# Attention with exact-shift softmax: row-maximum products over 64 rows instead of 128

## What was changed

The two products of a row-maximum unit read only the 64 rows of their own head, in both operands: the stationary one (128 queries) and the moving one (512 keys). What is summed is rounded queries times rounded keys; the rounded queries times the keys' low parts are no longer in it. The waits for the copied queries and for the keys' low parts go, and the second half of the keys is waited for by its rounded parts.

```diff
--- before.py
+++ after.py
@@ -527,13 +527,11 @@
                 wait(pe, max_done, g * UNITS + u)
                 if u == 0:
                     pe.wait_ge(qk_hi_done, 2 * (4 * p + 2 + 2 * (g % 2)))
-                    pe.wait_ge(copies_in[p % 2 * 4 + 1 + 2 * (g % 2)], 32 * (p // 2 + 1))
-                    pe.wait_ge(qk_lo_done, 2 * (4 * p + 1))
                 if u == 2:
-                    pe.wait_ge(qk_lo_done, 2 * (4 * p + 3))
+                    pe.wait_ge(qk_hi_done, 2 * (4 * p + 3))
                 for i in range(2):
-                    mm = pe.matmul(banks[:, i, :], q[g % Q_SLOTS][:, i, 0, t * P:(t + 1) * P],
-                                   k[p % 2][:, i, 0, h * BANK:(h + 1) * BANK], start=True, stop=True)
+                    mm = pe.matmul(banks[:, i, :], q[g % Q_SLOTS][OWN[i], i, 0, t * P:(t + 1) * P],
+                                   k[p % 2][OWN[i], i, 0, h * BANK:(h + 1) * BANK], start=True, stop=True)
                 mm.then_inc(rows_ready, 1)
 
             def scores(s):
```

## What the kernel has to compute

```python
def _L0_conv_ref(x, Wq, Wk, Wv, Wp):
    HEADS = 12
    B, C, H, W = x.shape            # 8, 768, 32, 32
    ...
    def conv1x1(Wm):
        y = jnp.einsum('oc,bchw->bohw', Wm, x)
        return y.reshape(B, h, dh, N)
    q = conv1x1(Wq); k = conv1x1(Wk); v = conv1x1(Wv)
    scale = 1.0 / jnp.sqrt(jnp.asarray(dh, dtype=x.dtype))
    scores = jnp.einsum('bhdn,bhdm->bhnm', q, k) * scale
    attn = jax.nn.softmax(scores, axis=-1)
    out = jnp.einsum('bhnm,bhdm->bhdn', attn, v)
    out = out.reshape(B, C, H, W)
    return jnp.einsum('oc,bchw->bohw', Wp, out)
...
x = x + _L0_conv_ref(_gn(x), Wq, Wk, Wv, Wp)
```

## Where the time went without the edit

| what | value |
|---|---|
| time, median of 3 runs | 449.06 us (449.02 to 449.53) |
| time of the profiled execution | 449.37 us |
| span of the profiled execution, slowest core | 447.8 us |
| TensorE busy | 428.7 us, 96% |
| VectorE busy | 342.3 us, 76% |
| GpSimd busy | 316.5 us, 71% |
| ScalarE busy | 289.8 us, 65% |
| TensorE's granted clock, mean of the slowest core | 0.999 |

### One profiled run, no edit

How to read it: one execution, slowest core, us unless ns; L and a number is a source line. 1 busy time by engine, 2 the same in 40 slices (tenths; PEclk the granted TensorE clock), 3 DMA queues, 4 the chain that set the end, 5 groups by cost and what they waited for, 6 DMA issues and landing times.

```text
span 447.8 us, 7763 instructions; the slowest of 8 cores (446.2 to 447.8 us)
## 1 busy us (share of the span) xinstructions
PE 428.7 (96%) x1929; PEld 353.3 (79%) x1929; DVE 342.3 (76%) x442; ACT 289.8 (65%) x530; POOL 316.5 (71%) x154
## 2 busy tenths in 40 slices
PE   0799999999999999999999999999999999999997
PEld 0589999977887888878788887878877777877886
DVE  2666333178889999899999999899998989776421
ACT  1676311137987777879778788877888688786000
POOL 0658300027898779999899998998989989687600
PEclk9999999999999999999999999999999999999999
DMA  7574000003121212225422153314343216100655
GB/s 202 191 235 106 1 0 1 0 23 60 33 54 23 48 37 72 43 54 153 130 61 61 38 176 95 85 38 96 116 132 118 70 26 197 41 24 1 206 196 186
DMA packets 29848, 38.40 MB, mean 86 GB/s; under 512 B 15592, under 2 KB 15984, under 8 KB 29808
## 3 DMA queue, kind: packets, MB, share of 16 engines
q1 hardware_dynamic: 29808, 37.93, 30.2%
HBM read 23.66 MB, written 7.91 MB: 70 GB/s over the span
## 4 chain that ended last, share of the span: by engine, by line
PE 87%; issue 3%; DVE 3%; ACT 2%; DMA 2%; POOL 2%; SPq 0%; DVEq 0%; ACTq 0%; POOLq 0%
PE psum L502 22%; PE psum L574 17%; PE psum L557 17%; PE psum L519 11%; PE psum L535 10%; PE psum L589 9%; DMA v<-in_x 2%; POOL p_lo L862 1%; PE psum L714 1%; ACT p_hi L780 1%; ACT p L778 1%; DVE parts L999 1%; DVE half_max L964 0%; DVE v L1018 0%; POOL w_parts L854 0%
## 5 line engine op out<-in xcount | busy, mean ns | idle before, releaser
L862 POOL TENSOR_TENSOR p_lo<-p,p_hi 128x1024 fp32r<-128x1024 f32 x93 | 222.7, 2405 | 34.0 <-ACT p_hi L780 31.1
L778 ACT ACTIVATE p<-psum 128x512 f32<-128x512 f32 x192 | 115.5, 601 | 61.9 <-PE psum L557 61.0
L964 DVE TENSOR_REDUCE half_max<-psum 128x2 f32<-128x1024 f32 x96 | 116.4, 1213 | 35.2 <-PE psum L535 34.1
L999 DVE TRANSPOSE_TENSOR_REDUCE parts<-p 128x32 f32<-128x1024 f32 x96 | 118.8, 1237 | 7.0 <-ACT p L778 4.7
L780 ACT ACTIVATE p_hi<-psum 128x512 fp32r<-128x512 f32 x192 | 116.2, 605 | 0.0
L502 PE MATMUL psum<-xn,w_parts 128*128 128x512 f32 x432 | 111.8, 390 | 0.6 <-POOL w_parts L854 0.5
L557 PE MATMUL psum<-q,k 128*128 128x512 f32 x384 | 105.1, 392 | 0.6 <-ACT p_hi L780 0.5
L502 PEld LDWEIGHTS psum<-xn,w_parts 128*128 128x128 f32 x432 | 80.6, 188 | 18.5 <-issue 1.8
L557 PEld LDWEIGHTS psum<-q,k 128*128 128x128 f32 x384 | 71.0, 188 | 19.1 <-issue 4.9
L574 PE MATMUL psum<-p_lo,v_parts 128*128 128x512 f32 x192 | 63.2, 390 | 0.5 <-POOL p_lo L862 0.5
L574 PE MATMUL psum<-p_hi,v_parts 128*128 128x512 f32 x192 | 63.4, 391 | 0.2 <-DVE v L1018 0.2
(11 more groups left out here) (96 smaller groups left out, 417.3 us busy)
## 6 DMA issues: line engine op xcount, KB each, us to landing
wp_parts<-v SPq DMA_DIRECT2D x12, 384.0 KB, 4.5
raw_weights<-in_wqk SPq DMA_DIRECT2D x10, 384.0 KB, 3.8
v<-in_x SPq DMA_DIRECT2D x6, 512.0 KB, 10.2
k<-k SPq DMA_DIRECT2D x24, 128.0 KB, 2.3
q<-q SPq DMA_DIRECT2D x24, 128.0 KB, 2.3
recip_all<-recip_rows SPq DMA_DIRECT2D x24, 128.0 KB, 3.0
p<-in_x SPq DMA_DIRECT2D x12, 256.0 KB, 4.3
out<-p SPq DMA_DIRECT2D x11, 256.0 KB, 4.2
```

Of the source, the lines that this page charges most:

```text
L778: act.activation(p32[:, s % P_SLOTS, place], psum[:, SCORES + i, :], ACT.Exp, scale=SCALE).then_inc(exp_done, 1)
L862: pool.tensor_tensor(p_lo[:, s % SPLITS, :], p32[:, s % P_SLOTS, :], f32(p_hi[:, s % SPLITS, :]), ALU.subtract).then_inc(p_lo_done, 1)
L964: dve.tensor_reduce(half_max[:, :, t, h], banks, AX.X, ALU.max, negate=True).then_inc(max_done, 1)
L999: dve.tensor_reduce(parts[:, t, :], p32[:, s % P_SLOTS, :].rearrange("p (c j) -> p c j", j=SQUARE), AX.X, ALU.add, apply_transpose=True).t ...
```

## A guess before measuring

The prediction took TensorE to set the pace where the change acts, with VectorE capping the gain from 94 to 370 us; it summed 449.1 - 2 - 8 + about 1 of friction to a stated 442 us, range 434 to 457 us.

## Measured

Slower: a run takes 2.9% more time than it did.

The changed kernel is slower: 462.3 us (461.8 to 462.8) against 449.0 us beside it, ratio 1.0293 with a 95% interval of 1.0281 to 1.0305. That is 13.3 us more. The span of the profiled execution went from 447.8 to 460.3 us (12.5 us). TensorE's clock was granted in full in both. Lines have moved by two: the row-maximum products are now L533, the scores L555, the values L572.

The account below looks back on a forecast made before the run.

Parts of the forecast that it names:

- Two products on different rows run side by side: Row-maximum pairs: 64-row products on different rows and banks overlap, 0.23 us instead of 0.45 us, up to 21.8 us over 96 pairs.
- The handover between full-height and half-height products: Between 128-row and 64-row products, 94 to 370 us: costs part of the gain, leaving likeliest 7 to 8 us.
- the long stage: The stretch from 94 to 370 us with 84 pairs, where 19.1 us would shrink 276 us to 257 us.
- The strongest way to the other side: Array empties at both passages: each pair pays 0.34 us against 0.23 us saved, ending 11 us later, 460 us; slower 0.31.
- The first 9 pairs: Pairs between 48 and 94 us: 2.0 us nearly free gain, since the other engines idle there.
- VectorE, busy for 255 of 276 us, caps the gain at 13 us: Between 94 and 370 us: VectorE reaches about 97%, the stretch takes some 263 us, at most 13 us come out.
- The sum: Whole kernel: 449.1 less 2 early, less 8 between 94 and 370 us, plus about 1 of friction, given as 442 us.
- The removed waits: Waits for copies and low parts ahead of the maximum products: off the path, so dropping them gains nothing.
- TensorE's row is unbroken: Where the change acts, TensorE's matmuls set the pace without gaps; maximum products wait only 0.2 us in all, on VectorE.

## Afterwards

### Why the prediction was right or wrong

The prediction was wrong in its direction: it said 442 us, in a range of 434 to 457 us, and the kernel takes 462.3 us. The main cause of the loss is the passage of TensorE from 128-row to 64-row products and back, around every row-maximum pair. It costs 0.42 us a unit on the path that sets the end, more than the 0.23 us that the pair saves by running side by side. With the two products of a unit set apart, one ahead of the products with the values and one behind them, so that 82 of the 96 units passed twice, the kernel took 516.2 us, 0.66 us more for each: the passage once more, and the 0.23 us of running side by side.

- *Two products on different rows run side by side, which saves 0.227 us a pair, 21.8 us in all.* Right. With both products on the same 64 rows the changed kernel took 482.6 us, 20.4 us more; with each pair issued twice it took 483.4 us, 0.221 us more a pair. The Trainium skill, "TensorE: Matmul & The Clock Gate", Part 3, says that products on different row groups start some 4 ns apart; the trace agrees, with two records of 497 ns inside 0.50 us.
- *The handover between full-height and half-height products takes part of the gain.* This is the step that failed. The prediction let it leave 7 to 8 us of gain in the long stage, without a row to price it. It takes all of the gain and 0.20 us a unit more, 0.42 us in all. In the trace the load of the 64-row weights begins only at 257.24, though the last 128-row product in front began at 256.93, and the next 128-row load begins only 0.43 us later, at 257.67; the kernel before started such loads 0.22 us ahead of their products. The Trainium skill, "TensorEngine Tiling (Array Packing)", Key Properties, says that a change of the tiling mode drains TensorE. By that rule, the trace agrees: the loads on both sides wait until the products of the other height are nearly through.
- *The strongest way to the other side: the array empties at both passages, 2 x 0.17 = 0.34 us, and the kernel ends 11 us later, at 460 us.* This is what happened, and it had been given too small a chance: slower stood at 0.31, and the range ended at 457 us, below this rival's own 460 us. Its hole at both passages is in the trace; the size was 0.42 us in place of 0.34 us. That its 460 us came so near to 462.3 us is in part luck: 0.20 us net a unit makes 19 us, not 11, and 6 of the 19 came back elsewhere. The prediction had both numbers, a product of 397 ns at a spacing of 227 ns, and from them a hole that outweighs the gain; it preferred a smaller cost for which no row spoke.
- *The first 9 pairs, early in the kernel, are nearly free gain, 2.0 us.* They lost too: from the second to the eighth of these pairs it was 21.60 us before (54.94 to 76.54) and 22.52 us after (54.61 to 77.13), 0.15 us more a pair.
- *VectorE, busy for 255 of 276 us, caps the gain at 13 us.* It never came to that. TensorE became slower still, and in the changed kernel VectorE was busy for 246.6 us of the same stretch.
- *The sum, 449.1 - 2 - 8 + 1 = 442 us.* Its terms make 440 us. The slip has no part in the outcome.
- *The removed waits bring nothing.* Right for the changed kernel: with the waits for the copied queries and the keys' low parts put back it took 462.2 us.
- *TensorE's row is unbroken, and its maximum products wait 0.2 us in all, on VectorE.* This was read too low. The 0.2 us are only the part of the wait in which no earlier product is still recorded as running; the starts show a longer wait, as told below.

The size of the loss, 13 us and not 19 us, follows from the kernel before, in which TensorE waited for VectorE more than the prediction read. Its chain of waits late in the kernel:

```profile
365.50 0.06 DVE half_max L964
...
366.64 0.64 DVE part L1023
...
368.67 0.91 DVE half_max L964
...
371.24 0.54 DVE parts L999
...
372.52 1.24 DVE half_max L964
...
373.89 0.70 PE psum L535 x2
```

From 365 to 374 us VectorE, not TensorE, set the pace. A slower TensorE gives it time there, and the chain of the changed kernel has no VectorE piece in that part. From the last projection product to the last row-maximum product the kernel before took 376.5 - 339.1 = 37.4 us and the changed one 388.8 - 351.0 = 37.8 us, with 13 pairs in it that should have cost 2.6 us. Between the first score product and the last projection product it was 240.6 and 251.7 us, 11.1 us more where 72 pairs at 0.20 us make 14.4 us. There the kernel before lost some 0.3 us at least once in a group of 8 steps, at 11 pairs in all, which the changed one doesn't show (its pairs stand at 0.43 us throughout). Two of them in its chain, and the VectorE reduction in front of the first:

```profile
218.80 0.05 issue
218.85 0.70 PE psum L535 x2
...
245.65 0.04 issue
245.70 0.70 PE psum L535 x2
```

```profile
217.47 1.23 DVE L964 TENSOR_REDUCE half_max<-psum 128x2 f32<-128x1024 f32 x1
```

The reduction ends at 217.47 + 1.23 = 218.70 us, and the pair that waits for it starts at 218.85 us, 0.15 us later. In the changed kernel the same pair (225.72) starts 0.63 us after its reduction (223.86 + 1.23 = 225.09):

```profile
223.86 1.23 DVE L962 TENSOR_REDUCE half_max<-psum 128x2 f32<-128x1024 f32 x1
...
225.72 0.50 PE L533 MATMUL psum<-k,q 64*128 64x512 f32 x2
```

So the slower TensorE reaches these pairs when VectorE is done. That this gave back most of the 6 us (3.3 + 2.2 us in the two stretches) is read from the two traces; no run tested it. Open, too, is what the 0.42 us consist of. By the recorded starts and durations some 0.1 us of each of the two ways is the load's later start, and some 0.1 us goes with a load that no longer hides under the product in front (the first products on either side last 0.50 us and not 0.39 us); but the ends of products are modelled in the profile, and each run that had one part had the other.

### What to carry to other kernels

Products over half the rows pay when they stand in long blocks: inside one, a pair on different rows costs what one full product does, but each block costs about 0.42 us for the way in and out. A pair saves 0.23 us at 512 columns, so a block of one pair loses, and by this estimate a block of two pairs, four products, would about break even; no run tried that in place of four full-height products. Where full-height products stand on both sides, keep the small ones at full height, as the kernel before did by giving the other 64 rows something useful, or gather several units in one block if there are PSUM banks to hold them (not tried here). And where a saving hangs on a handover that no row prices, the rival built from rows deserves the larger chance. A small wait in the table of idle time doesn't mean that an engine never waited: set the start of the waiting product against the end of the operation that it waits for.

### What the runs showed of the hardware that was not expected

A passage between 128-row and 64-row products cost 0.42 us there and back at the full granted clock, nearly two products of 512 columns (0.227 us each). It showed in no wait for a semaphore: only as "issue" ahead of the weight loads, 33.4 and 20.8 us in the two groups (6.9 and 1.4 us before), and as a longer mean of the first products on the other side (440 ns against 391 ns for the high-part value products). With both products on the same 64 rows two loads took 0.29 us together, so the second was done before the first product ended, and the second product ended 0.23 us behind the first. Two loads onto different rows took 0.19 us together, as long as one. With each pair issued twice, the second pair started 0.34 us behind the first and lasted 0.40 us in place of 0.50 us: the first products behind a passage are the long ones, on 64 rows as on 128. Between projection products of 384 columns, early in the kernel, a unit lost 0.15 us in place of 0.20 us.
